# Layer-norm statistics with epsilon folded into the aggregate, in a four-layer gated kernel on one core

## What was changed

The buffer `stats` gets nine numbers per row in place of six: behind the two triples that `bn_stats` writes stands a third one that never changes, with count 0, mean 0 and epsilon times 128 in the place of count times variance. `bn_aggr` reads all nine, so what it writes as variance is the variance plus epsilon. There is one such buffer for each of the three values of epsilon, twice over, and successive norms take the two in turn. The third triples are filled in the setup stage by four more memsets on DVE. On POOL the addition (L574) and its wait go, and the power reads `mv` itself. All else stands as it was.

```diff
+EPS = sorted(set(NORMS.values()))
...
-        stats = sb("stats", [P, NB, 6])
+        stats = sb("stats", [P, len(EPS), 2, 9])
         mv = sb("mv", [P, NB, 2])
-        vr = sb("vr", [P, NB])
         rstd = sb("rstd", [P, NB])
...
-            def rsqrt(col, eps, ready):
+            def rsqrt(col, ready):
 
                 pool.wait_ge(*ready)
-                ch.do(pool.tensor_scalar(vr[:, col:col + 1], mv[:, col, 1:2], eps, None, ALU.add))
-                ch.sync()
-                ch.do(pool.tensor_tensor(rstd[:, col:col + 1], vr[:, col:col + 1], mhalf[:, 0:1], ALU.pow),
-                      sem("rstd_ready"))
+                ch.do(pool.tensor_tensor(rstd[:, col:col + 1], mv[:, col, 1:2], mhalf[:, 0:1], ALU.pow), sem("rstd_ready"))
...
-            def norm_stats(src, b):
-                ch.do(v.bn_stats(stats[:, b, :], src))
+            def norm_stats(stage, src, b):
+
+                st_ = stats[:, EPS.index(NORMS[stage]), norm_turn[stage, b] % 2, :]
+                ch.do(v.bn_stats(st_[:, 0:6], src))
                 ch.sync()
-                ch.do(v.bn_aggr(mv[:, b, :], stats[:, b, :]), sem("stats_ready"))
+                ch.do(v.bn_aggr(mv[:, b, :], st_), sem("stats_ready"))
...
                     ch.do(v.memset(magic[:, :], MAGIC))
+                    ch.do(v.memset(stats[:, :, :, 6:8], 0.0))
+                    for i, eps in enumerate(EPS):
+                        ch.do(v.memset(stats[:, i, :, 8:9], eps * D))
                     ch.do(v.memset(ones[:, :], 1.0), sem("ones_ready"))
```

More of the change, by code:

```diff
@@ L711, in _ @@
                 if stage in NORMS:
-                    rsqrt(b, NORMS[stage], (sem("stats_ready"), norm_turn[stage, b]))
+                    rsqrt(b, (sem("stats_ready"), norm_turn[stage, b]))
         @block.tensor
@@ L1453, in _ @@
                         loaded(dve, "x")
-                    norm_stats(x[:, b, :], b)
+                    norm_stats(stage, x[:, b, :], b)
                 elif stage in ("x1_norm", "x3_norm"):
-                    norm_stats(x[:, b, :], b)
+                    norm_stats(stage, x[:, b, :], b)
                 elif stage in Z_STAGES:
@@ L1727, in _ @@
                     ch.sync()
-                    norm_stats(t2[:, b, :], b)
+                    norm_stats(stage, t2[:, b, :], b)
                 elif stage in ("a_norm", "b_norm"):
```

## What the kernel has to compute

```python
def _layernorm(x, axis=-1, eps=1e-05):
    m = jnp.mean(x, axis=axis, keepdims=True)
    v = jnp.var(x, axis=axis, keepdims=True)
    return (x - m) / jnp.sqrt(v + eps)
...
x = x + jnp.tanh(g_xattn[0]) * _L0_xattn_ref(_layernorm(x, axis=-1), ctx_1024, ctx_1024, ...)
x = x + jnp.tanh(g_ffn[0]) * _L0_ffn_ref(_layernorm(x, axis=-1), ...)
```

## The kernel as it stood

| | |
|---|---|
| median of 3 runs | 487.75 us |
| lowest and highest of them | 486.81 and 490.71 us |
| the profiled execution | 487.12 us |
| its span, first to last instruction | 485.1 us |
| mean granted TensorE clock, as a share of full speed | 0.946 |
| busy PE, DVE, ACT, POOL | 398.4, 379.5, 318.1, 259.6 us |

### Profiler output for the unedited kernel

The page is one execution under the profiler, slowest core; times in us unless marked ns, Lnnn a source line. Parts: engine busy times, 40 slices in busy tenths (PEclk is TensorE's granted clock), DMA queues, the critical chain, the costliest instruction groups (busy, mean ns, idle before and its releaser), DMA issues.

```text
span 485.1 us, 11566 instructions
## 1 busy us (share of the span) xinstructions
PE 398.4 (82%) x4212; PEld 255.9 (53%) x4212; DVE 379.5 (78%) x1061; ACT 318.1 (66%) x664; POOL 259.6 (54%) x415
## 2 busy tenths in 40 slices
PE   2747877699999886026999999999999999999996
PEld 1634444456576532005656676666565666667442
DVE  4756987987989967877967787988988878877842
ACT  2248887655554367633898878867558558999660
POOL 3654889836667794912746432144885756312200
PEclk9999997799999999555999999999999999999998
DMA  6950000470000000000000000000000000000001
GB/s 181 260 45 13 3 1 1 131 201 2 2 1 1 1 1 1 0 0 0 2 3 1 3 1 3 3 2 3 1 1 2 1 0 3 2 3 3 1 13 32
DMA packets 26003, 11.30 MB, mean 23 GB/s; under 512 B 16358, under 2 KB 22876, under 8 KB 25948
## 3 DMA queue, kind: packets, MB, share of 16 engines
q1 hardware_dynamic: 25948, 10.56, 8.8%
HBM read 10.03 MB, written 0.52 MB: 22 GB/s over the span
## 4 chain that ended last, share of the span: by engine, by line
PE 46%; DVE 25%; ACT 12%; POOL 8%; issue 6%; SPq 1%; DMA 1%; DVEq 0%; ACTq 0%
PE psum L721 13%; PE psum L907 6%; PE psum L892 3%; PE psum L894 3%; PE psum L893 3%; POOL work L670 3%; ACT phase L1286 3%; ACT phase L1113 2%; PE psum L998 2%; PE psum L728 2%; POOL rstd L576 2%; DVE stats L1325 2%; PE psum L1088 2%; PE psum L1040 2%; DVE work L1603 2%
## 5 line engine op out<-in xcount | busy, mean ns | idle before, releaser
L670 POOL TENSOR_TENSOR work<-work 128x512 f16<-128x512 f32 x64 | 74.3, 1184 | 37.4 <-ACT work L1174 37.4
L574 POOL TENSOR_SCALAR vr<-mv 128x1 f32<-128x1 f32 x88 | 19.6, 222 | 87.3 <-DVE mv L1327 86.1
L1711 DVE TENSOR_REDUCE qs<-psum 128x4 f16<-128x512 f32 x96 | 59.6, 688 | 7.8 <-PE psum L998 7.5
L1113 ACT ACTIVATE phase<-psum 128x1024 f16<-128x1024 f16 (+2 forms) x60 | 50.7, 867 | 12.5 <-PE psum L721 5.3
L576 POOL TENSOR_TENSOR rstd<-vr,mhalf 128x1 f32<-128x1 f32 x88 | 50.6, 575 | 7.3
L1227 ACT ACTIVATE work<-psum 128x512 f32<-128x512 f32 x64 | 37.3, 595 | 25.0 <-PE psum L894 22.3
L1174 ACT ACTIVATE work<-work 128x512 f16<-128x512 f32 x64 | 37.7, 627 | 23.6 <-DVE work L1603 17.0
L1286 ACT ACTIVATE phase<-psum 128x512 f32<-128x512 f32 x96 | 49.7, 615 | 1.7 <-PE psum L721 1.6
L907 PE MATMUL psum<-wout,work 128*128 128x128 f16 x768 | 49.0, 222 | 0.8 <-POOL work L670 0.8
L892 PE MATMUL psum<-zTh,split 128*128 128x512 f16 x128 | 49.4, 386 | 0.2 <-POOL zTl L675 0.2
L893 PE MATMUL psum<-zTl,split 128*128 128x512 f16 x128 | 49.3, 385 | 0.0
(11 more groups left out here) (338 smaller groups left out, 981.2 us busy)
## 6 DMA issues: line engine op xcount, KB each, us to landing
stage_f<-in_L_ffn_W_in SPq DMA_DIRECT2D x1, 2048.0 KB, 9.9
stage_f<-in_L_ffn_w SPq DMA_DIRECT2D x1, 2048.0 KB, 9.6
x<-in_x SPq DMA_DIRECT2D x1, 512.0 KB, 4.1
c<-in_ctx SPq DMA_DIRECT2D x1, 512.0 KB, 5.4
w<-in_L_ffn_W SPq DMA_DIRECT2D x2, 256.0 KB
out<-x SPq DMA_DIRECT2D x8, 64.0 KB, 1.6
phase<-in_L_ffn_w_up SPq DMA_DIRECT2D x1, 192.0 KB
phase<-in_L_ffn_w_gate SPq DMA_DIRECT2D x1, 192.0 KB
```

Of the source, the lines that this page charges most:

```text
L670: ch.do(pool.tensor_tensor(hidl[:, n % 2, k, :], act[:, n % 2, k, :], hidh[:, n % 2, k, :], ALU.subtract), sem("hid_low"))
L1113: ch.do(A(out, view(u), ACT.Copy), banks.freed(stage, b, name))
L1711: ch.do(v.tensor_reduce(groups(qs[:, b, :, 3 * DA:3 * DA + 1], 4)[:, j], u, AX.X, ALU.max, negate=True), free_of(stage, b, f"s{j}"))
```

## On the chip

Run time went down by 0.93%.

| | before | after |
|---|---|---|
| median, us | 488.33 (7 runs, 486.63 to 490.71) | 483.54 (7 runs, 483.16 to 484.75) |
| profiled execution: time, span, mean granted clock | 487.12, 485.1, 0.946 | 483.16, 481.0, 0.949 |

The ratio of the times is 0.9907, with a 95% interval of 0.988 to 0.9934: faster by 4.8 us, about 1%. The forecast was 485.0 with 482.0 to 488.6.

A forecast was written before the change was run, and what follows sets the result against it. No single engine bounds the kernel; only places on the chain pay. Gains of 3.0 us, less 0.3 for the aggregate and 0.2 given back, made 2.5 net: 484.6 profiled, 485.0 as median, range 482.0 to 488.6.

The forecast's parts named there:

- First rounds: First layer's first norms: seventh z from 17.46 to 16.1 us as DVE's rounds take over the pace; 1.4 us gained.
- a sign of being wrong: Listed among what would show the forecast wrong: a first z on DVE later than 12.2 us.
- Heads: First layer's heads, near 50 us: L710 on POOL also needs `hv`, so a shorter norm gains 0; other end 0.9 us.
- The norm at 80 us: z and the wide L657 both move up after the same power; the collision stays, 0.30 us gained.
- Second layer: Norms at 160 to 172 us: POOL's backlog goes, L664 holds up the z of 168.32 less; 0.4 us gained.
- Third layer: Three norms on the chain, at 227.6, 332.00 and 364.12 us: gains of 0.30, 0.26 and 0.30 us.
- The aggregate: Nine numbers in place of six: 12 ns more each, 28 of 88 on the chain, 0.3 us lost.
- The setup's memsets: Four new memsets on DVE, ahead of its 4.54 us of idling before the first z: cost nothing.
- Handed back: Rival: stretches behind the small gains swallow them, as by three new z meetings with wide differences; 487.3 us, chance 0.15.
- The dear aggregate: Rival: the aggregate costs 91 ns more on most norms, 6.2 us lost against 3.0 gained; 490.3 us, chance 0.08.
- POOL mattered more: Rival: first layer's first norms gain 2.4 us and its heads 0.9, 1.9 us more; about 483, chance 0.12.
- Narrow work that holds DVE up: Rival: 22 additions of 0.222 us on the chain also stop delaying DVE, 4.9 us more; about 480, chance 0.03.

## Afterwards

### Why the prediction was right

The direction and the mechanism were right: small gains at places on the chain. The size was a little small: 2.5 us net by the forecast, 2.9 by the two traces and 3.2 to 3.4 by the experiments at equal clock. The forecast of 485.0 lies between the two medians, 483.54 and 485.35, which differ for the most part by their clock. That the sum comes so near is in part luck, since two terms came out too small and one too large. The forecast also held a change of 1% for about what can be told from none; the interval of the first set, 0.988 to 0.9934, is narrower than that.

- First rounds: 1.4 forecast, 1.55 measured (6.37 to 4.82). The working held, DVE's round is the new bound. It was a little too careful: one norm became 0.33 us shorter and not 0.30, in part since the power's mean fell from 575 to 554 ns. And the waits that it added to DVE's rounds came to less: the six rounds took 4.06 us (12.31 to 16.37) where it had 4.2. The first z stood at 12.31, later than the 12.2 that was named as a sign of being wrong, but L603 had started 0.45 later.
- Heads: 0 and 0. It rested on one chance, that `hv` comes last at POOL, and one kernel with these norms alone confirms it.
- The norm at 80 us: 0.3 at the z (0.77 to 0.45 of waiting), with the collision kept, as said. But the stretch up to there shows nothing of it beside its own scatter, so whether it was passed on is open.
- Second layer: 0.4 forecast, 0.63 measured (97.35 to 96.72), mis-sized because the forecast followed one meeting of a z with a wide POOL instruction, and the same backlog ruled a second one, that of the layer's last z (1.12 to 0.86).
- Third layer: 0.30 + 0.26 + 0.30 = 0.86 forecast. The last stretch is 1.04 us shorter, but 0.35 of that had come with the additions kept as well, and 0.30 is the last z itself, whose wait fell from 0.75 to 0.44; it was not passed on, as an add 9.41 us behind that z before is 9.72 behind it after. That leaves about 0.4 us for the missing additions, half of the forecast. At 227 us and at 332 nearly all of the gain was taken back, within 10 and 2 us, with PE in the chain (the 2.50 us of L942) and with a longer t beside POOL. At the t of 364 it stayed: counted from the start of the stretch this t is 0.60 us earlier after than before, and 0.2 with all additions kept. The forecast counted all three as passed on. The z's at 431 and 446 us waited 0.3 less each and gave it back at once, as it had it for the rest of this layer and the fourth.
- The aggregate: 12 ns forecast, 14 measured. The 0.3 us lost for it were too small to be seen, but the share of the path that 24 numbers show gives the same 0.3.
- The setup's memsets cost nothing, as said: the one of zeros took 0.07 us, and the wait of DVE's first z behind them is still 4.62 us long.

The rivals. Handed back: refuted as a whole, 3.4 us stay at equal clock, though it holds for the norms at 227 and 332 us. The dear aggregate: refuted by 196 ns, and by 264 ns for 24 numbers. POOL mattered more: refuted where it was priced, as the first rounds stopped at 1.55 and the heads at 0. By the number alone the first median, 483.54, would have been nearer to its 483 than to 485.0; only the traces tell the two apart. Narrow work that holds DVE up: the z's of 15.19 and 15.71 took 0.35 us while POOL ran its eight powers from 12.02 to 16.19, against 1.17 us beside a wide difference. The wide ones hold a z up to about their own end: 80.36 + 1.15 = 81.51 for L657, and 80.43 + 1.17 = 81.60 for the z. So the rule of the Trainium skill that the prediction weighed ("SBUF — State Buffer", "Who interferes with whom", an exclusive lock for a whole instruction, on the port pair that VectorE shares with GpSimd) is borne out by the wide instructions here and by none of the narrow ones that were looked at.

### What to carry to other kernels

An instruction taken from an engine that mostly waits pays where that engine sets the pace, and only until the next engine does: here 8 of 88 places made half of the gain that the traces place. Work out the next engine's own round at each place before summing; the forecast's 0.65 us did that and came within 0.2 us. And before a difference of 1% is explained, compare runs at equal granted clock and on the same chip: here two medians of one kernel differed by 1.8 us, for the most part with the clock, and the kernel before differed by up to 1.0 us between three chips at one clock.

### What was not expected of the hardware

An aggregate's time goes by the numbers it reads more than the statistics do: 182 ns for 6, 196 for 9 and 264 for 24, so about 4.5 ns for each number, where 290 ns for 128 make at most 2.3 for the statistics and the slope between the two operations had given 0.9.

A power takes 0.52 us in a row of eight (4.17 / 8) and 0.57 behind an addition that it waits for.

The granted clock falls in different places in different executions of one kernel, as the windows from 160 to 170 us and at the end of the span show, and 0.001 of its mean goes with 0.27 us. Whether the change itself makes the higher mean more likely (6 of its 13 runs had at least 0.948, and 14 of the 75 of before) can't be told from so few.
